# A gated cross-attention kernel: position bias and mask are summed on GpSimd ahead of the scores, and the mask matmuls leave TensorE

## Chip, cores and metric

The kernel runs on one core of one Trainium2 chip. The metric is the device time of one launch in microseconds; the lower the better. The inputs lie in the chip's HBM when it starts, and the output is written there.

## What is computed

Two Flamingo layers follow each other on 8 sequences of 128 tokens with 512 features. The change concerns the first attention only:

```python
# first attention, per sequence b: 32 heads of 128, x is the layer-normed input
x = rmsnorm(hidden_states, ln_weight)
h_q, h_k, h_v = x @ w_q.T, ctx @ w_k.T, ctx @ w_v.T        # split into 32 heads
score = einsum('bqhd,bkhd->bhqk', h_q, h_k)
score = score + position_bias[None]                        # one 128x128 bias per head
score = where(mask, score, -inf)
score = softmax(score); score = where(mask, score, 0)
attn  = einsum('bhqk,bkhd->bqhd', score, h_v)
out   = hidden_states + attn @ w_out.T
```

Then follow a feed-forward layer whose three weight matrices are first quantized to NF4 and dequantized, a second attention (32 heads of 16), and a feed-forward layer with 4-bit integer weights. Each is added to the running x with a gate tanh(g).

## The kernel before

The program is written engine by engine: each of the five engines has its own instruction list, in an order written out by hand, and semaphores connect them. A setup phase normalizes and transposes the inputs and turns the mask into `maskneg`, a bf16 tensor of 128 x 1024 with 0 or -1e30 (128 queries, 8 sequences of 128 keys). Then comes `attention0_phase` (L487), a loop over 8 groups of 4 heads.

**TensorE** in one group (L882 and before): `scores(0)` for head 0; the value projection `values(b)` of all four heads for 8 sequences; then for h = 1, 2, 3: query projection in two halves, first half of the key projection, `transpose_probs(h-1)` (L859), second half of the key projection, `weigh_values(h-1)` (L866), `scores(h)` (L847). Then the output projection of heads 0 and 1, `project_out(0, t)` for 8 sequences t, the projections for the next group's head 0 with the transposes and weighting of head 3 in between, and `project_out(1, t)`. Every fp32 product of the projections is made of three matmuls of rounded high and low parts (L816 to L818). All projections share four PSUM banks `pj`; a bank is used again when ScalarE has copied it, or VectorE has added it to the output (`s_ev`, `s_oadd`). So `project_out(pair, t)` with t of 4 or more needs the add of t - 4.

**Scores.** A head is scored in two halves of four sequences, one PSUM bank `sc` each. L852 writes the mask into the bank as the product of a bf16 identity with `maskneg` (128x512), then four fp32 matmuls of 128x128 (L854) add the scores on top of it. VectorE reads the bank and adds the head's bias (L742), writing `prob`, a buffer of two heads; it takes the row maxima (L745). ScalarE makes the exponentials with their row sums (L648). VectorE scales by the reciprocal sums (L752 to L757), TensorE transposes (L863), ScalarE copies (L655), TensorE multiplies with the values (L870), ScalarE takes the high part (`a_hi`, L660) and VectorE the low part (`a_lo`, L764).

**Beside it** VectorE and ScalarE dequantize the NF4 weights of the next phase. A chunk of 128x512 needs 15 levels: ScalarE computes a sign (L640), VectorE folds it into the code (L202, for the first level L201), and at the end multiplies by the block maxima (L208). The start of a chunk has L180 to L187. The levels are spread by hand over VectorE's list: 2 and 20 around the values, then 5 or 6 and 2 before each `bias_and_max`, 1 or 2 behind each output add (`add_out`, L767; its instruction is L771). A last part of 384 columns is dequantized ahead of the loop.

**GpSimd** splits the weights (`split`, L571): a cast for the high part (L582), a subtract for the low part (L585), 16 times a group in the order of `SPLITS`; for a query or key weight it first waits until TensorE has read the one before. It also starts the loads of the NF4 chunks (L589).

**SyncE (SP)** loads the weights and, once per group, the bias of its four heads (`bias_sb`, L555 and L556), when the last `bias_and_max` of the group before has read the old one.

Of the kernel before, what the change touches and what calls it, by code (L numbers as in the profile page):

```python
# [59 lines left out]
def nth(per_group, g, n):  # L60


    assert -per_group <= n < per_group
    return g * per_group + (per_group + n + 1)
# [6 lines left out]
def flamingo(nc, x, ctx_in, mask, gains, lnw, pbias, wqk0, wv0, wo0, nf4_src, gq, gs, gz, nibble_shift, wkv1, wq1, wo1, out):  # L71
    stack = ExitStack()
    with stack:
# [17 lines left out]
        M.ident = sb("ident", [P, P], F32)  # L91
        M.ident_b = sb("ident_b", [P, P], BF16)
        M.tg = sb("tg", [P, 4], F32)
# [118 lines left out]
def setup_phase(nc, M, sb, sem, x, ctx_in, mask, gains, lnw, wkv1, wqk0, wv0):  # L212
# [32 lines left out]
    with ExitStack() as local:  # L245
# [38 lines left out]
        @block.gpsimd  # L284
        def _(pool):
            pool.memset(M.ident[:, :], 0.0).then_inc(s_id, 1)
            pool.memset(M.ident_b[:, :], 0.0).then_inc(s_id, 1)
            pool.wait_ge(s_id, 2)
            for t in (M.ident, M.ident_b):
                pool.affine_select(out=t[:, :], in_=t[:, :], compare_op=ALU.not_equal, fill=1.0, base=0,  # L290
                                   pattern=[[-1, P]], channel_multiplier=1).then_inc(s_id, 1)
            pool.wait_ge(s_w, 16)
            for m in range(2):
                pool.tensor_copy(wkv_hi[:, m, :], wkv[:, m, :]).then_inc(s_id, 1)
                pool.wait_ge(s_id, 5 + m)
                pool.tensor_tensor(wkv_lo[:, m, :], wkv[:, m, :], wkv_hi[:, m, :], ALU.subtract).then_inc(s_wsplit, 1)
            for b in range(NB):
                pool.wait_ge(s_gx, b + 1)
                pool.tensor_tensor(M.acc[:, b, :], gated[:, b, :], M.acc[:, b, :], ALU.add).then_inc(s_acc, 1)
            for n in range(KT):  # L300
                pool.wait_ge(s_first_hi, n + 1)
                pool.tensor_tensor(first[n][1], first[n][2], first[n][0], ALU.subtract).then_inc(s_first_vlo, 1)
# [88 lines left out]
        def _(pe):  # L391
# [11 lines left out]

            pe.wait_ge(s_id, 4)
            for t in range(NB):
# [45 lines left out]
def attention0_phase(nc, M, sb, sem, pbias, wqk0, wv0, wo0, nf4_src):  # L451
# [10 lines left out]
    s_oadd = sem("s_oadd")  # L462
    s_score = sem("s_score")
    s_biased = sem("s_biased")
    s_max = sem("s_max")
# [26 lines left out]
    with ExitStack() as local:  # L492
# [37 lines left out]
        def _(sp):  # L530
# [17 lines left out]
            for i in range(2):  # L548
                sp.sem_inc(s_raw_v[i], 16 * (KT // 2))
            sp.dma_start(nraw[:, GH - 1, 0:NFTAIL], nf4_src[:, tail]).then_inc(s_tin, 16)  # L550
            with sp.Fori(0, GROUPS) as g:
                load_qk(g, 1)
                load_o(g, 0)
                load_o(g, 1)
                sp.wait_ge(s_biased, nth(2 * GH, g, -1))  # L555
                sp.dma_start(bias_sb[:, :, :], pbias[g]).then_inc(s_bias, 16)  # L556
                load_qk(g, 2)
                load_v(g, 0)
                load_v(g, 1)
                load_qk(g, 3)  # L560
                load_o(g, 2)
                load_o(g, 3)
                load_qk(g, GH)
                load_v(g, 2)
                load_v(g, 3)
            sp.wait_ge(s_ktwice, 16 * 4)

        @block.gpsimd
        def _(pool):
# [17 lines left out]
            def load_nf4(g, c):  # L587
                pool.wait_ge(s_nout[c], nth(16, g, -1))
                pool.dma_start(nraw[:, c, :], nf4_src[:, bass.ts(g * GH + c, NFC)]).then_inc(s_nin[c], 16)  # L589

            pool.sem_inc(s_whi, N_SP)
            pool.sem_inc(s_wlo, N_SP)  # L592
            with pool.Fori(0, GROUPS) as g:
                for n, (m, i) in enumerate(SPLITS):
                    if n < GH:
                        load_nf4(g, n)
                    split(g, m, i)

        @block.scalar
# [99 lines left out]
        def _(dve):  # L699
# [15 lines left out]
            with dve.Fori(0, GROUPS) as g:  # L715
# [22 lines left out]
                def bias_and_max(h):  # L738
                    for j in range(2):
                        part = prob[:, h % 2, half(j)].rearrange("p (b k) -> p b k", b=QUAD)  # L740
                        dve.wait_ge(s_score, nth(2 * GH, g, 2 * h + j))
                        dve.tensor_tensor(part, M.sc[j][:, :].rearrange("p (b k) -> p b k", b=QUAD),  # L742
                                          bias_sb[:, h:h + 1, :].broadcast_to([P, QUAD, S]), ALU.add).then_inc(s_biased, 1)
                        dve.wait_ge(s_biased, nth(2 * GH, g, 2 * h + j))
                        dve.tensor_reduce(nmax[:, h % 2, QUAD * j:QUAD * (j + 1)], part, AX.X, ALU.max,  # L745
                                          negate=True).then_inc(s_max, 1)
# [26 lines left out]

                dve.wait_ge(s_bias, g * 16 + 16)
                bias_and_max(0)
# [24 lines left out]
        def _(pe):  # L800
# [36 lines left out]
            with pe.Fori(0, GROUPS) as g:  # L837
# [9 lines left out]
                def scores(h):  # L847

                    pe.wait_ge(s_ev, nth(N_EV, g, ev_at["k", h, 1] if h else ev_at["k", GH, 1] - N_EV))
                    for j in range(2):  # L850
                        pe.wait_ge(s_biased, nth(2 * GH, g, 2 * h + j - 2))
                        pe.matmul(M.sc[j][:, :], M.ident_b[:, :], M.maskneg[:, half(j)], start=True, stop=False)  # L852
                        for b in range(QUAD * j, QUAD * (j + 1)):
                            mm = pe.matmul(M.sc[j][:, in_half(b)], qT[:, tile(b)], kT[:, tile(b)], start=False,  # L854
                                           stop=(b % QUAD == QUAD - 1))
                        mm.then_inc(s_score, 1)
# [848 lines left out]
```

## Time and profile before

| | us |
|---|---|
| median of 3 runs | 1616.21 |
| lowest, highest | 1613.5, 1616.36 |
| the profiled execution: its span, first to last instruction | 1611.1 |
| TensorE matmuls busy in the span | 1498.7 (93%) |
| TensorE weight loads busy | 1232.2 (76%) |
| VectorE busy | 1193.7 (74%) |
| ScalarE busy | 838.8 (52%) |
| GpSimd busy | 449.8 (28%) |

The page gives no time of the profiled execution other than its span; what lies around it is seen from the median. The attention loop fills the stretch from about 69 to 965 us, 112 us a group. Lines named L... are lines of the kernel before. PE is TensorE, PEld its weight loads, DVE VectorE, ACT ScalarE, POOL GpSimd, SP SyncE. Busy time of TensorE is the union of instructions that overlap in its pipeline, so the distance between two starts, not a duration, tells what one costs in a stream.

### The profile page before, as it was taken

To read this page: it belongs to the slowest core of one execution; us is meant where nothing else is said; L and a number is where in the kernel's file an instruction comes from. 1 tells how busy PE (TensorE), PEld (TensorE's weight loads), DVE (VectorE), ACT (ScalarE), POOL (GpSimd) and SP (SyncE) were. 2 spreads that over 40 slices of the span, in tenths; PEclk is the share of its full clock that TensorE was granted. 3 is DMA by queue.
4 is the path that set the end of the run, shared out by engine and by line. 5 is a ranking of instruction groups with operands and counts; after the bars stand their busy time and mean duration, and the time that the engine had idled before them with its cause. 6 is when DMAs were issued, how large, how long until landed. Compare 5 with 4: busy or idle time off the path is not lost. (4 is left out here: it accounts for less than half of the span.)

```text
span 1611.1 us, 25958 instructions
## 1 busy us (share of the span) xinstructions
PE 1498.7 (93%) x7452; PEld 1232.2 (76%) x7484; DVE 1193.7 (74%) x2342; ACT 838.8 (52%) x1949; POOL 449.8 (28%) x425
## 2 busy tenths in 40 slices
PE   4879999999999999999999996999988999699999
PEld 3657887878878888878788885888767788477777
DVE  7588788798888888887997977222554886878843
ACT  5276475575665664764755754231324897133221
POOL 4322332333143243223332420000015554033300
PEclk8899999999999999999999997999999999899999
DMA  4411310301212112103003103120003442133201
GB/s 166 175 38 41 99 46 20 111 33 61 70 52 77 41 46 85 54 25 111 33 27 104 39 7 111 59 76 1 1 9 105 101 97 62 42 112 101 64 14 40
DMA packets 72637, 102.91 MB, mean 64 GB/s; under 512 B 13648, under 2 KB 39632, under 8 KB 72528
## 3 DMA queue, kind: packets, MB, share of 16 engines
q1 hardware_dynamic: 63920, 84.73, 17.0%
q0 software_dynamic: 2560, 8.39, 1.8%
q10 hardware_dynamic: 6080, 8.98, 1.5%
q14 instruction: 56, 0.46, 0.1%
q8 instruction: 21, 0.34, 0.1%
HBM read 86.15 MB, written 13.83 MB: 62 GB/s over the span
## 5 line engine op out<-in xcount | busy, mean ns | idle before, releaser
L202 DVE SCALAR_TENSOR_TENSOR ncode<-nsign,ncode 128x512 f32<-128x512 bf16 (+1 forms) x462 | 373.5, 808 | 60.7 <-ACT nsign L640 29.8
L640 ACT ACTIVATE nsign<-nnorm 128x512 bf16<-128x512 f32 x480 | 285.2, 626 | 69.2 <-DVE ncode L202 62.1
L1624 PE MATMUL pj<-xT_hi,wT_hi 128*128 128x512 f32 x352 | 142.6, 405 | 15.2 <-DVE wT_lo L1528 7.9
L582 POOL CAST qk_hi<-raw_qk 128x512 fp32r<-128x512 f32 x64 | 47.9, 748 | 383.7 <-PE pj L818 369.7
L1626 PE MATMUL pj<-xT_hi,wT_lo 128*128 128x512 f32 x352 | 139.6, 396 | 0.0
L1625 PE MATMUL pj<-xT_lo,wT_hi 128*128 128x512 f32 x352 | 139.1, 395 | 0.0
L648 ACT ACTIVATE prob<-prob,nmax 128x128 f32<-128x128 f32 x256 | 99.3, 389 | 52.1 <-DVE nmax L745 52.1
L816 PE MATMUL pj<-cT_hi,qk_hi 128*128 128x512 f32 x264 | 111.0, 420 | 0.2 <-ACT V L612 0.2
L771 DVE SCALAR_TENSOR_TENSOR acc<-pj,tg,acc 128x512 f32<-128x512 f32 x128 | 93.3, 745 | 21.7 <-PE pj L818 21.7
L816 PE MATMUL pj<-v_hi,cT_hi 128*128 128x512 f32 x256 | 102.7, 401 | 6.5 <-ACT V L612 6.5
L816 PE MATMUL pj<-xT_hi,qk_hi 128*128 128x512 f32 x264 | 105.1, 398 | 2.5 <-POOLq L592 1.8
L818 PE MATMUL pj<-cT_hi,qk_lo 128*128 128x512 f32 x264 | 107.1, 406 | 0.0
L817 PE MATMUL pj<-cT_lo,qk_hi 128*128 128x512 f32 x264 | 106.9, 405 | 0.0
L1546 DVE TENSOR_TENSOR hT<-pj,silu 128x512 f32 (+1 forms) x44 | 30.3, 689 | 103.1 <-PE pj L1626 100.4
L818 PE MATMUL pj<-xT_hi,qk_lo 128*128 128x512 f32 x264 | 103.8, 393 | 0.0
L817 PE MATMUL pj<-xT_lo,qk_hi 128*128 128x512 f32 x264 | 103.0, 390 | 0.0
L817 PE MATMUL pj<-v_lo,cT_hi 128*128 128x512 f32 x256 | 101.8, 398 | 0.0
L818 PE MATMUL pj<-v_hi,cT_lo 128*128 128x512 f32 x256 | 101.8, 398 | 0.0
L816 PE MATMUL pj<-o_hi,a_hi 128*128 128x512 f32 x256 | 100.4, 392 | 0.0
L818 PE MATMUL pj<-o_hi,a_lo 128*128 128x512 f32 x256 | 99.7, 389 | 0.0
L817 PE MATMUL pj<-o_lo,a_hi 128*128 128x512 f32 x256 | 99.6, 389 | 0.0
L1624 PEld LDWEIGHTS pj<-xT_hi,wT_hi 128*128 128x128 f32 x352 | 66.6, 189 | 39.5 <-DVE wT_lo L1528 11.5
(216 smaller groups left out, 3598.3 us busy)
## 6 DMA issues: line engine op xcount, KB each, us to landing
raw_qk<-in_wqk SPq DMA_DIRECT2D x32, 512.0 KB, 4.3
nraw<-in_nf_src POOLq DMA_DIRECT2D x32, 256.0 KB, 4.1
raw_o<-in_wo SPq DMA_DIRECT2D x32, 256.0 KB, 2.7
raw_v<-in_wv SPq DMA_DIRECT2D x32, 256.0 KB, 4.1
nf_dq<-nraw ACTq DMA_DIRECT2D x32, 256.0 KB, 2.2
raw<-nf_dq SPq DMA_DIRECT2D x32, 256.0 KB, 3.2
raw_first<-in_gq SPq DMA_DIRECT2D x18, 256.0 KB, 2.7
k1d_hi<-k_dram SPq DMA_DIRECT2D x32, 128.0 KB, 2.8
```

What stands on the lines that cost most here:

```text
L202: return dve.scalar_tensor_tensor(code, sign, float(NF4_CODE[k + 1]), code, op0=ALU.min, op1=ALU.max)
L582: pool.tensor_copy(dst, src).then_inc(s_whi, 1)
L640: act.activation(nsign[:, k % 4, :], nnorm[:, c % 2, :], ACT.Sign, bias=-nf4_threshold(lev)).then_inc(s_nsign, 1)
L648: e = act.activation(prob[:, h % 2, tile(b)], prob[:, h % 2, tile(b)], ACT.Exp, bias=nmax[:, h % 2, b:b + 1], accum_out=rsum[:, h % 2, b:b ...
L771: dve.scalar_tensor_tensor(M.acc[:, t, :], M.pj[n % 4][:, :], M.tg[:, 0:1], M.acc[:, t, :], op0=ALU.mult, op1=ALU.add).then_inc(s_oadd, 1)
L816: pe.matmul(bank, w, m, start=first, stop=False)
L817: pe.matmul(bank, w, ml, start=False, stop=False)
L818: return pe.matmul(bank, wl, m, start=False, stop=last)
L1546: dve.tensor_tensor(hT[:, t, half(j)], M.pj[2 * j + 1][:, :], silu[:, j, :], ALU.mult).then_inc(s_h, 1)
L1624: pe.matmul(bank, hi, M.xT_hi[:, k, half(j)], start=(k == 0), stop=False)
L1625: pe.matmul(bank, hi, M.xT_lo[:, k, half(j)], start=False, stop=False)
L1626: mm = pe.matmul(bank, lo, M.xT_hi[:, k, half(j)], start=False, stop=(k == KT - 1))
```

## The change

GpSimd gets a function `seed`. For each half of a head it adds the broadcast bias and `maskneg` and writes the sum into `prob`, as soon as the transposes of the head that used this half of `prob` before are done. It runs once before the loop for head 0, and then behind each key split: seed 1, 2, 3 behind the key split of their head, and seed 0 of the next group behind the last key split. VectorE's first step adds the scores to what lies in `prob`, in place. The mask matmul and the bf16 identity are gone, and each score matmul stands for itself. The bias of the next group is loaded at the end of the group, when seed 3 is done, and the first one ahead of the loop. The host pads the bias by one group of zeros, as the last group seeds and loads once too often.

```diff
@@ setup, GpSimd
-            pool.memset(M.ident_b[:, :], 0.0).then_inc(s_id, 1)
-            for t in (M.ident, M.ident_b):
-                pool.affine_select(out=t[:, :], in_=t[:, :], compare_op=ALU.not_equal, fill=1.0, base=0,
-                                   pattern=[[-1, P]], channel_multiplier=1).then_inc(s_id, 1)
+            pool.affine_select(out=M.ident[:, :], in_=M.ident[:, :], compare_op=ALU.not_equal, fill=1.0, base=0,
+                               pattern=[[-1, P]], channel_multiplier=1).then_inc(s_id, 1)
@@ attention0_phase, SyncE
+            sp.dma_start(bias_sb[:, :, :], pbias[0]).then_inc(s_bias, 16)
             with sp.Fori(0, GROUPS) as g:
                 load_qk(g, 1)
                 load_o(g, 0)
                 load_o(g, 1)
-                sp.wait_ge(s_biased, nth(2 * GH, g, -1))
-                sp.dma_start(bias_sb[:, :, :], pbias[g]).then_inc(s_bias, 16)
                 load_qk(g, 2)
...
                 load_v(g, 2)
                 load_v(g, 3)
+                sp.wait_ge(s_seeded, nth(2 * GH, g, 2 * 3 + 1))
+                sp.dma_start(bias_sb[:, :, :], pbias[g + 1]).then_inc(s_bias, 16)
@@ attention0_phase, GpSimd
+            def seed(g, h):
+                if h == 0:
+                    pool.wait_ge(s_bias, g * 16 + 16)
+                for j in range(2):
+                    pool.wait_ge(s_pT, nth(2 * GH, g, 2 * h + j - 4))
+                    pool.tensor_tensor(prob[:, h % 2, half(j)].rearrange("p (b k) -> p b k", b=QUAD),
+                                       bias_sb[:, h:h + 1, :].broadcast_to([P, QUAD, S]),
+                                       M.maskneg[:, half(j)].rearrange("p (b k) -> p b k", b=QUAD),
+                                       ALU.add).then_inc(s_seeded, 1)
+
+            pool.sem_inc(s_seeded, 2 * GH)
+            pool.wait_ge(s_pT, 2 * GH)
+            seed(0, 0)
             with pool.Fori(0, GROUPS) as g:
                 for n, (m, i) in enumerate(SPLITS):
                     if n < GH:
                         load_nf4(g, n)
                     split(g, m, i)
+                    if m == "k":
+                        seed(g if i < GH else g + 1, i % GH)
@@ attention0_phase, VectorE, bias_and_max
+                        dve.wait_ge(s_seeded, nth(2 * GH, g, 2 * h + j))
                         dve.wait_ge(s_score, nth(2 * GH, g, 2 * h + j))
                         dve.tensor_tensor(part, M.sc[j][:, :].rearrange("p (b k) -> p b k", b=QUAD),
-                                          bias_sb[:, h:h + 1, :].broadcast_to([P, QUAD, S]), ALU.add).then_inc(s_biased, 1)
+                                          part, ALU.add).then_inc(s_biased, 1)
...
-                dve.wait_ge(s_bias, g * 16 + 16)
                 bias_and_max(0)
@@ attention0_phase, TensorE, scores
-                        pe.matmul(M.sc[j][:, :], M.ident_b[:, :], M.maskneg[:, half(j)], start=True, stop=False)
                         for b in range(QUAD * j, QUAD * (j + 1)):
-                            mm = pe.matmul(M.sc[j][:, in_half(b)], qT[:, tile(b)], kT[:, tile(b)], start=False,
-                                           stop=(b % QUAD == QUAD - 1))
+                            mm = pe.matmul(M.sc[j][:, in_half(b)], qT[:, tile(b)], kT[:, tile(b)], start=True, stop=True)
```

Two places show what moves. The first is TensorE between the weighted values of head 0 and the next projection; `sc` is the score bank. Before:

```order
276 L870 MATMUL tp<-probT,V 128x128 x8
277 L849 REGISTER_ALU
278 L852 MATMUL sc<-maskneg,ident_b 128x512
279 L854 MATMUL sc<-kT,qT 128x128 x4
280 L852 MATMUL sc<-maskneg,ident_b 128x512
281 L854 MATMUL sc<-kT,qT 128x128 x4
282 L812 REGISTER_ALU
```

And in the changed program:

```order
274 L882 MATMUL tp<-probT,V 128x128 x8
275 L863 REGISTER_ALU
276 L867 MATMUL sc<-kT,qT 128x128 x8
277 L826 REGISTER_ALU
278 L837 REGISTER_ALU
```

Two matmuls per head are gone and nothing else stands in their place.

The second is GpSimd in the middle of a group, from the key split of head 2 to the value split behind it. Before:

```order
55 L579 REGISTER_ALU
56 L582 CAST qk_hi<-raw_qk 128x512
57 L583 REGISTER_ALU
58 L585 TENSOR_TENSOR qk_lo<-raw_qk,qk_hi 128x512
59 L582 CAST v_hi<-raw_v 128x512
60 L583 REGISTER_ALU
61 L585 TENSOR_TENSOR v_lo<-raw_v,v_hi 128x512
```

And in the changed program:

```order
58 L578 REGISTER_ALU
59 L581 CAST qk_hi<-raw_qk 128x512
60 L582 REGISTER_ALU
61 L584 TENSOR_TENSOR qk_lo<-raw_qk,qk_hi 128x512
62 L594 REGISTER_ALU
63 L595 TENSOR_TENSOR prob<-bias_sb,maskneg 128x512
64 L594 REGISTER_ALU
65 L595 TENSOR_TENSOR prob<-bias_sb,maskneg 128x512
66 L581 CAST v_hi<-raw_v 128x512
67 L582 REGISTER_ALU
68 L584 TENSOR_TENSOR v_lo<-raw_v,v_hi 128x512
```

The two halves of a seed stand between the key split and the value split, which moves back behind them. The same happens behind the other three key splits of a group.

## Rows read from the trace of the kernel before

**Rows 1.** Windows: us, busy (count) per engine, PEclk, DMA share, GB/s; one group
```profile
517.00:629.00 112.00, 109.63 (x548) 91.75 (x551) 95.73 (x168) 69.20 (x165) 36.45 (x36) 0.98 0.18 58
```
**Rows 2.** Waits of TensorE, 180 to 850 us: total, times, longest
```profile
PE tp L863 <- DVE prob L757: 12.0, 12, 1.6
```
**Rows 3.** Waits of VectorE, 519 to 581 us
```profile
DVE acc L771 <- PE pj L818: 2.7, 1, 2.7
DVE prob L742 <- issue: 1.0, 1, 1.0
...
DVE rsum L752 <- ACT prob L648: 0.4, 1, 0.4
```
**Rows 4.** Groups of instructions: count, busy us, mean ns, idle us before them
```profile
L202 DVE SCALAR_TENSOR_TENSOR ncode<-nsign,ncode 128x512 f32<-128x512 bf16 (+1 forms) x462 | 373.5, 808 | 60.7 <-ACT nsign L640 29.8
...
L585 POOL TENSOR_TENSOR qk_lo<-raw_qk,qk_hi 128x512 fp32r<-128x512 f32 x64 | 90.0, 1406 | 11.6 <-POOL qk_hi L582 11.4 <-DMA nf_dq<-nraw 0.2
...
L582 POOL CAST qk_hi<-raw_qk 128x512 fp32r<-128x512 f32 x64 | 47.9, 748 | 383.7 <-PE pj L818 369.7 <-DMA raw_qk<-in_wqk 14.0
...
L742 DVE TENSOR_TENSOR prob<-sc,bias_sb 128x512 f32<-128x512 f32 x64 | 43.7, 683 | 7.4 <-issue 7.1 <-DVE nraw L208 0.3
```
**Rows 5.** Timeline of TensorE, scores of head 1: start us, us, instruction
```profile
568.29 0.38 PE L852 MATMUL sc<-maskneg,ident_b 128*128 128x512 bf16 x1
568.51 1.05 PE L854 MATMUL sc<-kT,qT 128*128 128x128 f32 x8
```
**Rows 6.** Timeline of GpSimd and VectorE from 519 us: key split, output adds
```profile
519.09 1.29 POOL L585 TENSOR_TENSOR qk_lo<-raw_qk,qk_hi 128x512 fp32r<-128x512 f32 x1 [0.18 <-POOL qk_hi L582]
...
530.37 1.65 DVE L208 TENSOR_TENSOR nraw<-ncode,nabs 128x512 f32<-128x512 f32 x1
531.94 0.74 DVE L771 SCALAR_TENSOR_TENSOR acc<-pj,tg,acc 128x512 f32<-128x512 f32 x1
```
**Rows 7.** Timeline, 565 to 573 us: levels beside the key split of head 2, bias add of head 1
```profile
565.62 4.40 DVE L202 SCALAR_TENSOR_TENSOR ncode<-nsign,ncode 128x512 f32<-128x512 bf16 x4
...
572.53 0.69 DVE L742 TENSOR_TENSOR prob<-sc,bias_sb 128x512 f32<-128x512 f32 x1
```
**Rows 8.** Timeline of VectorE, scaling of head 1, both halves
```profile
576.07 3.36 DVE L757 TENSOR_SCALAR prob<-prob,rsum 128x128 f32<-128x128 f32 x4
...
579.75 0.87 DVE L757 TENSOR_SCALAR prob<-prob,rsum 128x128 f32<-128x128 f32 x4
```
**Rows 9.** Timeline, head 2: levels beside its value split, transposes
```profile
588.86 2.45 DVE L202 SCALAR_TENSOR_TENSOR ncode<-nsign,ncode 128x512 f32<-128x512 bf16 x2
...
597.84 1.14 PE L863 MATMUL tp<-ident,prob 128*128 128x128 f32 x8
```
**Rows 10.** Timeline, 605 to 611 us: levels, output adds 0 to 3, projection 4
```profile
605.94 1.48 DVE L202 SCALAR_TENSOR_TENSOR ncode<-nsign,ncode 128x512 f32<-128x512 bf16 x2
...
609.98 2.72 DVE L771 SCALAR_TENSOR_TENSOR acc<-pj,tg,acc 128x512 f32<-128x512 f32 x4
...
611.09 0.39 PE L816 MATMUL pj<-o_hi,a_hi 128*128 128x512 f32 x1
```
**Rows 11.** Timeline of TensorE, transposes of head 1, both halves
```profile
579.49 0.66 PE L863 MATMUL tp<-ident,prob 128*128 128x128 f32 x4 [1.61 <-DVE prob L757]
580.68 0.90 PE L863 MATMUL tp<-ident,prob 128*128 128x128 f32 x4 [0.54 <-DVE prob L757]
```
**Rows 12.** Windows of 4.6 us behind those transposes, two of eight groups
```profile
692.80:697.40 4.60, 4.60 (x16) 3.69 (x17) 4.12 (x7) 1.70 (x3) 0.00 (x0) 0.63 0.00 0
805.10:809.70 4.60, 4.60 (x28) 4.07 (x29) 4.12 (x7) 2.62 (x6) 0.94 (x1) 1.00 0.00 0
```
**Rows 13.** Timeline of the start: last NF4 part, first value projection
```profile
72.85 12.82 DVE L202 SCALAR_TENSOR_TENSOR ncode<-nsign,ncode 128x384 f32<-128x384 bf16 x14
...
88.79 0.80 PE L816 MATMUL pj<-v_hi,cT_hi 128*128 128x512 f32 x1 [6.50 <-ACT V L612]
```
**Rows 14.** DMA issues: KB each, median us to landing
```profile
bias_sb<-in_pbias SPq DMA_DIRECT2D x8, 256.0 KB, 3.9
```

More of the change, by code:

```diff
@@ L91, in flamingo @@
         M.ident = sb("ident", [P, P], F32)
-        M.ident_b = sb("ident_b", [P, P], BF16)
         M.tg = sb("tg", [P, 4], F32)
@@ L286, in _ @@
             pool.memset(M.ident[:, :], 0.0).then_inc(s_id, 1)
-            pool.memset(M.ident_b[:, :], 0.0).then_inc(s_id, 1)
-            pool.wait_ge(s_id, 2)
-            for t in (M.ident, M.ident_b):
-                pool.affine_select(out=t[:, :], in_=t[:, :], compare_op=ALU.not_equal, fill=1.0, base=0,
-                                   pattern=[[-1, P]], channel_multiplier=1).then_inc(s_id, 1)
+            pool.wait_ge(s_id, 1)
+            pool.affine_select(out=M.ident[:, :], in_=M.ident[:, :], compare_op=ALU.not_equal, fill=1.0, base=0,
+                               pattern=[[-1, P]], channel_multiplier=1).then_inc(s_id, 1)
             pool.wait_ge(s_w, 16)
@@ L294, in _ @@
                 pool.tensor_copy(wkv_hi[:, m, :], wkv[:, m, :]).then_inc(s_id, 1)
-                pool.wait_ge(s_id, 5 + m)
+                pool.wait_ge(s_id, 3 + m)
                 pool.tensor_tensor(wkv_lo[:, m, :], wkv[:, m, :], wkv_hi[:, m, :], ALU.subtract).then_inc(s_wsplit, 1)
@@ L402, in transposed @@
                 mm.then_inc(s_tr, 1)
-            pe.wait_ge(s_id, 4)
+            pe.wait_ge(s_id, 2)
             for t in range(NB):
@@ L463, in attention0_phase @@
     s_score = sem("s_score")
+    s_seeded = sem("s_seeded")
     s_biased = sem("s_biased")
@@ L1684 @@
         "gains": np.concatenate([a["g_xattn"], a["g_ffn"]]), "lnw": a["L0_xattn_ln_weight"],
-        "pbias": a["L0_xattn_position_bias"].reshape(GROUPS, GH, S, S).transpose(0, 2, 1, 3),
+        "pbias": np.pad(a["L0_xattn_position_bias"].reshape(GROUPS, GH, S, S).transpose(0, 2, 1, 3),
+                        ((0, 1), (0, 0), (0, 0), (0, 0))),
         "wqk0": np.pad(np.stack([by_head(a["L0_xattn_w_q"]), by_head(a["L0_xattn_w_k"])], 2)
```

## The prediction

> **What bounds the kernel now.** I read the windows first, one group of four heads at a time. A group takes 112 us and TensorE shows 109.63 of it busy, VectorE 95.73 [rows 1]. Taken alone this says that TensorE is the bound and that every matmul removed is won. The view of the waits corrects it. From 180 to 850 us TensorE waits for one thing only, VectorE's normalized probabilities, twelve times, 12.0 us: twice in each of six groups [rows 2]. So once per group VectorE is late. Then VectorE's own waits, between the first output add of a head pair (519.5 us) and that late place (581 us): 2.7 us at its start, for a matmul, and then only 1.0, 1.0 and 0.4 us that are not for TensorE (the last two rows stand for three) [rows 3]. In those 61 of 112 us VectorE's queue is the bound; TensorE has slack and gives it back as the wait at the transposes of head 1. In the other 51 us TensorE leads, but not by much, as the steps below show.
>
> The second thing to see is what GpSimd does to VectorE. The NF4 level step (L202) has a mean of 808 ns. Two undisturbed ones take 1.48 us [rows 10], 0.68 for the last and so 0.80 from start to start; where one GpSimd subtract is in the way, two take 2.45 us [rows 4, 9]. So one GpSimd TENSOR_TENSOR costs that stream about 0.97 us. The scaling by the row sums (L757) takes 0.87 us for four when alone and 3.36 us while GpSimd splits weights [rows 8]. The add that reads PSUM and one SBUF tensor (L742, 683 ns) does not stretch, nor does the output add L771 (0.74 us) [rows 4, 6].
>
> **What the change removes.** 64 mask matmuls. One is shown with 0.38 us, but they are pipelined: the next score matmul starts 568.51 - 568.29 = 0.22 us (to three digits 0.216) after the mask's start [rows 5]. So 64 of them are 13.8 us of TensorE's queue, 1.73 us a group. The Trainium skill ("TensorE: Matmul & The Clock Gate", Back-to-back issue gap) gives about 131 ns for one of N=512 in a stream of weight loads and matmuls; by that the masks would be worth 8.4 us at most. The row gives 216 ns, and the sum goes by it.
>
> Where do they count? Heads 0 and 1 are scored inside VectorE's 61 us: their 0.86 us become waiting. Head 2 is scored while the path runs from the weighted values over ScalarE's copy, VectorE's low part, two levels, bias, exp and scaling to the transposes of head 2, which are met with TensorE's second half following the first without slack [rows 9]: nothing again. Head 3 is scored before the first output projections, and there projection 4 needs add 0. That add begins at 609.98, lasts 0.74 (the row of four) and ends at 610.72; projection 4 starts at 611.09 [rows 10]. So 0.37 of its 0.43 us can be won before VectorE is the bound there too. Without any cost the change would win 8 x 0.37 = 3 us, not 13.8.
>
> **What it adds.** 66 GpSimd adds of 128x512 (two before the loop, eight a group). The nearest row is L585, two fp32 SBUF inputs: 1406 ns mean, 1.29 when undisturbed [rows 4, 6]. With a bf16 mask and a broadcast bias I take the same, 1.3 alone and 1.5 in company: 66 x 1.45 = 95 us more on GpSimd, which is idle two thirds of the time, so its own queue can take them. The semaphore it waits on (the transposes two heads earlier) is always there before. What counts is what VectorE loses. L742 reads the seeded buffer in place of the bias: one PSUM and one SBUF input as before, costed at nothing. I follow each pair of seeds through one group, always one VectorE instruction getting in between two of GpSimd's:
> - Head 1, behind the key split that begins its subtract at 519.09 [rows 6]. Four levels lie there between output adds; the adds are untouched, three of the levels wait: +1.5 us. The delay moves VectorE off the split of the output weights, where the dequantizing product now takes 1.65 instead of 0.69 us [rows 6], so about 0.8 is left.
> - Head 2, between its key split and the value split. VectorE has six levels there; each seed holds one and pushes the value split onto the last two: the bias add moves from 572.53 to about 575.7, of which 2.4 us is this pair's [rows 7]. But then the scaling of head 1 comes after the splits which now stretch it to 3.36 us, and gives 2.3 us back [rows 8]. Together with head 1's, the second half of the probabilities is ready 0.9 us later. Bounds: 0 if all is given back, 3.9 if nothing is (four seeds at 0.97). I take 0.9, as the splits are paced by TensorE and the order there is fixed.
> - Head 3, behind its key split: two levels wait for the two seeds, but the value split made one of them wait already (2.45 us) [rows 9]; +0.3 us, and the scaling with its own split is a little worse placed: the transposes of head 2 come 0.35 us later (0 to 1.9).
> - Head 0 of the next group, in front of the bias add of head 3: the two levels of 1.48 us [rows 10] become 2.45, +0.97 us. Add 0 then ends at 611.7, projection 4 was ready at 610.66 without its masks; it starts 0.6 us later than before (-0.37 to 1.6).
> - The clock. After the wait at head 1's transposes the granted clock is at half (1.2 GHz) for part of the next 4.6 us in five of eight groups, mean 0.63, and at full in three [rows 12]; (1 - 0.63) x 4.6 = 1.7 us of work is lost where it falls. TensorE's pause of 1.61 + 0.54 us [rows 11] grows by 0.86 + 0.9. I expect the half clock in all eight: 3 x 1.7 = 5.1 us (0 to 5.1).
> - The start. Seed 0 waits for its bias load (3.9 us to landing, in the median [rows 14]) and stands ahead of the first split. Fourteen small levels there take 12.82 us, and TensorE waits 6.50 us for what comes behind them [rows 13]. Two pairs more, at 0.8 us a seed, less what falls ahead of the levels: +2.5; with head 2's in that group 3.3 us (1 to 6).
>
> The bias load moves in SP's queue behind the wait for head 3's seed. What queues behind it is the next group's first weights, which GpSimd may not split before TensorE has projected the last head's queries, and the load itself has one head's projections, 36 matmuls of 0.23 us and more, to land before the next seed 0, against 3.9 us in the median [rows 14]. Nothing is charged; with that cover gone it would be some 4 us a group. Dropping the bf16 identity in the setup wins nothing, since the first transposes wait for a load.
>
> **Sum:** 3.3 (start and first group) + 7 x 0.9 (path to head 1's transposes) + 5.1 (clock) + 8 x 0.35 + 8 x 0.6 = 22.3 us. The profiled span is 1611.1 us, the runs' median 1616.21, 5.1 above it, which I keep: 1611.1 + 22.3 + 5.1 = **1638.5 us**, 1.4% slower. Lower ends of all terms: 1 + 0 + 0 + 0 - 3 = -2, 1614 us.
>
> The Trainium skill says the same of the cause ("SBUF — State Buffer", Who interferes with whom): a VectorE instruction with two SBUF inputs, or in a two-port mode, and a GpSimd instruction that reads SBUF exclude each other, and the second waits for the whole of the first. The trace agrees (0.97 us for one 1.3 us subtract), and it is the rule that speaks against this change.
>
> **Rivals.**
> 1. *TensorE is the bound after all.* 98% busy speaks for it, the 12 waits and the 2.4 us of idle in VectorE's 61 us against it. All masks count: 1616.2 - 13.8 = 1602 us. It decides if the seeds fall beside VectorE's PSUM work and VectorE comes to head 1's transposes 0.9 us earlier than now. Chance 0.10.
> 2. *The seeds are absorbed* by VectorE's idle places and by the splits moving apart; only the bound of head 3 is left, -3 to +3 us: 1613 to 1619. Chance 0.10.
> 3. *Nothing is given back.* Every seed costs its 0.97 us on VectorE's path: 7.8 a group, less 0.37, and 8 groups: 59 us, 1675. It needs the scaling to stay beside the splits. Against it: both move with TensorE. Chance 0.15.
> 4. *GpSimd's queue becomes late.* The seed waits for the bias load or sits ahead of a split that TensorE needs; the splits behind it come 3 us later. Against it: 369.7 us of the idle time ahead of its query and key casts end with TensorE, whose reading has to be done first [rows 4], so inside the loop it is early; only the start is in question, with no such wait ahead of it: two seeds and a load, 1.5 + 1.5 + 3.9 less what runs beside, some 5 us on top, 1643. Chance 0.05, and it lies in the range.
>
> That the masks are not gone is excluded by the order of the new program.
>
> **How the numbers follow.** The forecast has 0.60. Its own range is 1624 to 1652. A measurement of this kernel tells about 0.2%, 3.2 us, from no change. Faster: rival 1, 0.10. Same: rival 2, 0.10. Slower: the forecast, rivals 3 and 4, 0.80. Rival 1 and the upper half of rival 3 are left out, so the range is 1613 to 1660.
>
> **What would show it.** Right: 64 mask matmuls gone; TensorE's waits for the scaled probabilities grow from 1 us each on the mean to over 1.5; a new wait of about 1 us a group for the output add; L202's mean at 870 ns or more, L742 still at 683; the seeds at 1.3 to 1.8 us; a group at 114 to 115 us. Wrong: groups under 112 us; L202's mean unchanged; seeds much longer than 1.8 us; or VectorE waiting for seeds.

## The result, and the profile after

The changed kernel takes 1650.58 us (median of 4 runs, 1648.53 to 1650.99); the kernel before, on the same chip, 1615.53 us (1613.5 to 1616.36). The ratio is 1.0214, 95% interval [1.02, 1.0228]: slower by 35 us. The profiled span grew from 1611.1 to 1648.8 us, by 37.7.

Windows of the changed kernel, one row for each of two groups of four heads (us, busy and count of TensorE, its weight loads, VectorE, ScalarE, GpSimd; granted clock, DMA share, GB/s), answering to [rows 1]:

```profile
484.35:600.54 116.19, 110.13 (x544) 91.61 (x545) 100.56 (x169) 69.17 (x166) 49.52 (x44) 0.97 0.17 57
600.54:716.49 115.95, 109.94 (x545) 91.50 (x545) 100.66 (x169) 69.20 (x166) 49.02 (x44) 0.97 0.18 57
```

A group takes 116.0 us instead of 112. GpSimd has 13 us more in it, and VectorE 5 with the same number of instructions: they take longer. Groups of instructions (count, busy us, mean ns, idle us before them), answering to [rows 4]:

```profile
L201 DVE SCALAR_TENSOR_TENSOR ncode<-nsign,ncode 128x512 f32<-128x512 bf16 (+1 forms) x462 | 422.3, 914 | 48.8 <-ACT nsign L654 16.7
...
L595 POOL TENSOR_TENSOR prob<-bias_sb,maskneg 128x512 f32<-128x512 f32 x66 | 96.6, 1484 | 24.6 <-DMA bias_sb<-in_pbias 24.6
```

The level step went from 808 to 914 ns: 462 x 0.106 = 49 us of VectorE's time for 66 GpSimd instructions, 0.74 us for each. That counts in the splits that the seeds have moved onto other levels, and nothing that is given back elsewhere. The 66 cost 96.6 us of GpSimd, against the 95 of the forecast. Waits of TensorE, 180 to 870 us (total, times, longest), answering to [rows 2]:

```profile
PE tp L875 <- DVE prob L772: 30.6, 12, 4.7
PE pj L830 <- DVE acc L786: 5.0, 6, 0.8
```

The old wait grew from 12.0 to 30.6 us in six groups, and a second one is new: the output projection waits 0.8 us in each of the six groups for the first output add.

**Where the 37.7 us lie.** I cut each group at three events that both kernels have: the second half of head 1's transposes (T1), the second half of head 2's (T2), and the first output add of the second head pair (A). Starts of these instructions, in us:

```
                          before                        after                       sum of the difference
start to first T1         133.46                        136.93                      +3.5
A to next T1 (x7)         60.87 to 61.19, mean 61.02    63.71 to 63.88, mean 63.74  +19.1
T1 to T2 (x8)             16.07 to 17.65, mean 17.04    17.40 to 18.08, mean 17.97  +7.4
T2 to A (x8)              33.53                         34.24                       +5.7
last A to the end         645.89                        647.92                      +2.0
```

Half of the loss is in A to T1. Timeline of VectorE in the changed kernel in that stretch (start us, us), from the first output add (which waits 2.72 us as before [rows 3]) to head 1's scaling:

```profile
652.77 0.75 DVE L786 SCALAR_TENSOR_TENSOR acc<-pj,tg,acc 128x512 f32<-128x512 f32 x1 [2.72 <-PE pj L832]
653.44 2.33 DVE L201 SCALAR_TENSOR_TENSOR ncode<-nsign,ncode 128x512 f32<-128x512 bf16 x2
...
667.74 0.69 DVE L757 TENSOR_TENSOR prob<-sc,prob 128x512 f32<-128x512 f32 x1 [0.92 <-issue]
...
699.65 1.57 DVE L186 TENSOR_TENSOR nnorm<-nraw,nrec 128x512 f32<-128x512 f32 x1
701.13 5.94 DVE L201 SCALAR_TENSOR_TENSOR ncode<-nsign,ncode 128x512 f32<-128x512 bf16 x4
707.00 1.27 DVE L779 TENSOR_TENSOR a_lo<-tp,a_hi 128x512 fp32r<-128x512 f32 x2
708.20 2.38 DVE L201 SCALAR_TENSOR_TENSOR ncode<-nsign,ncode 128x512 f32<-128x512 bf16 x2
710.50 0.68 DVE L757 TENSOR_TENSOR prob<-sc,prob 128x512 f32<-128x512 f32 x1
...
714.02 0.88 DVE L772 TENSOR_SCALAR prob<-prob,rsum 128x128 f32<-128x128 f32 x4
...
715.55 0.87 DVE L772 TENSOR_SCALAR prob<-prob,rsum 128x128 f32<-128x128 f32 x4
```

And GpSimd beside it:

```profile
699.39 1.27 POOL L584 TENSOR_TENSOR qk_lo<-raw_qk,qk_hi 128x512 fp32r<-128x512 f32 x1 [0.18 <-POOL qk_hi L581]
700.62 3.18 POOL L595 TENSOR_TENSOR prob<-bias_sb,maskneg 128x512 f32<-128x512 f32 x2
...
707.68 0.61 POOL L581 CAST qk_hi<-raw_qk 128x512 fp32r<-128x512 f32 x1 [1.16 <-PE pj L832]
708.47 1.55 POOL L584 TENSOR_TENSOR qk_lo<-raw_qk,qk_hi 128x512 fp32r<-128x512 f32 x1 [0.18 <-POOL qk_hi L581]
```

The four levels between the two splits take 5.94 instead of 4.40 us [rows 7]; the scale of the normalized weights (L186) takes 1.57 instead of 0.69; and head 3's query split (GpSimd's at 707.68), which in the kernel before ran into the scaling of head 1 [rows 8], now meets a level ahead of head 1's bias add (the pair at 708.20 is 2.38 instead of 1.47). The instructions that read PSUM are as short as ever: two of a_lo in 1.27, L757 in 0.68. Last, TensorE at T1 (idle before, in brackets), answering to [rows 11]:

```profile
714.95 1.11 PE L875 MATMUL tp<-ident,prob 128*128 128x128 f32 x4 [4.66 <-DVE prob L772]
716.49 1.11 PE L875 MATMUL tp<-ident,prob 128*128 128x128 f32 x4 [0.42 <-DVE prob L772]
```

Its pause is 5.1 us instead of 2.15, and four transposes take 1.11 instead of 0.66 us. The window of 4.6 us behind them has a granted clock of 0.50, the lower level of 1.2 GHz throughout, in seven of the eight groups; in the first group it is 0.63, as in five groups before [rows 12].

### The profile page after: what moved, and what is told of

Same layout as the page of the kernel before. It is cut to its first block and busy times, and to the rows that moved or that the text cites. A ratio compares the mean times of both kernels' runs of the same rounds, so it can differ in the third digit from the quotient of the medians.

```text
span 1648.8 us, 26064 instructions
## 1 busy us (share of the span) xinstructions
PE 1506.5 (91%) x7420; PEld 1234.6 (75%) x7420; DVE 1233.4 (75%) x2342; ACT 838.8 (51%) x1949; POOL 551.8 (33%) x489
## 5 line engine op out<-in xcount | busy, mean ns | idle before, releaser
L201 DVE SCALAR_TENSOR_TENSOR ncode<-nsign,ncode 128x512 f32<-128x512 bf16 (+1 forms) x462 | 422.3, 914 | 48.8 <-ACT nsign L654 16.7
L581 POOL CAST qk_hi<-raw_qk 128x512 fp32r<-128x512 f32 x64 | 40.9, 638 | 344.9 <-PE pj L832 344.3
L595 POOL TENSOR_TENSOR prob<-bias_sb,maskneg 128x512 f32<-128x512 f32 x66 | 96.6, 1484 | 24.6 <-DMA bias_sb<-in_pbias 24.6
```

What stands on the lines that cost most here:

```text
L201: return dve.scalar_tensor_tensor(code, sign, float(NF4_CODE[k + 1]), code, op0=ALU.min, op1=ALU.max)
L581: pool.tensor_copy(dst, src).then_inc(s_whi, 1)
L595: pool.tensor_tensor(prob[:, h % 2, half(j)].rearrange("p (b k) -> p b k", b=QUAD), bias_sb[:, h:h + 1, :].broadcast_to([P, QUAD, S]), M.m ...
```

## The experiments

My theory after the result: GpSimd's reads of SBUF hold VectorE's SBUF instructions, VectorE sets T1 and T2, and removing matmuls gains nothing because TensorE waits there anyway. The rivals: the masks' removal did matter; what costs is something else in the seeds (the queue, the bias load, the semaphores); and, for the size, the seeds' places rather than their number. Ratios are against the kernel before on the same chip.

**1. The masks alone.** The kernel before without its mask matmuls and without seeds. The causal mask is left out.

```
-  pe.matmul(M.sc[j][:, :], M.ident_b[:, :], M.maskneg[:, half(j)], start=True, stop=False)
```

> The kernel before with the mask matmuls left out and no seeds (the mask is left out of the computation). Theory (VectorE's queue is the bound in 61 of 112 us of a group, and only head 3's masks lie on a TensorE path): the stretch from head 2's transposes to the first output add of the second pair is 0.37 us shorter in 8 groups, the one from there to head 1's transposes stays at 61 us, TensorE's pause there grows by 0.9 us; if that pause brings the half clock to all eight groups, 3 x 1.6 us come on top. Sum: 1613 to 1619. Rival (TensorE is the bound): 64 x 0.216 = 13.8 us less, 1602.

1615.46 us, ratio 0.9986 [0.9973, 0.9999]. T2 to A fell by 0.18 us, the others not (A to T1 61.18 to 61.47). The 13.8 us of matmuls are worth 0.14% in the median, 0.27% (4.4 us) by the end of the interval. Where they went is seen in TensorE's timeline at T1:

```profile
579.14 0.66 PE L861 MATMUL tp<-ident,prob 128*128 128x128 f32 x4 [2.46 <-DVE prob L757]
580.33 0.66 PE L861 MATMUL tp<-ident,prob 128*128 128x128 f32 x4 [0.54 <-DVE prob L757]
```

The pause is 2.46 + 0.54 us instead of 1.61 + 0.54 [rows 11]: 0.85 us more, the price of the four mask matmuls of heads 0 and 1 (4 x 0.216). TensorE is done sooner and waits longer for VectorE.

**2. The masks kept in the changed kernel.** Seeds and mask matmuls both, so that the mask is added twice.

```
+  pe.matmul(M.sc[j][:, :], M.ident_b[:, :], M.maskneg[:, half(j)], start=True, stop=False)
```

> The changed kernel with the mask matmuls still in TensorE's list (the mask counts twice, which changes no probability). Theory: the changed kernel is bound by VectorE where the scores are made, also at output projection 4, so the 13.8 us of TensorE work cost nothing: within 3 us of the changed kernel, 1648 to 1654. Rival (the masks' 13.8 us were won and the seeds cost 49): 1662 to 1665.

1650.93 us, ratio 1.0212 [1.0179, 1.0246], the same as the change. In the sum the masks count for nothing here either, within some 5 us. It is not nothing at each place, though: in six of seven groups A to T1 is 64.57 to 64.74 us instead of 63.74, and T1 to T2 is shorter, 17.56 in the mean instead of 17.97; over all groups +3.4 and -3.3 us. In the group that I compared, the query and key splits, which wait for TensorE to read the weights before, start 0.4 to 0.8 us later and so meet the levels elsewhere; and behind T1 the granted clock is 0.68 to 0.71 instead of 0.50 in five groups. That the two nearly cancel was in no expectation.

**3. Seeds that read nothing.** The adds replaced by memsets of the same buffer, with every wait and signal kept (nothing waits for `s_turn`). Bias and mask are left out.

```
-  pool.tensor_tensor(prob[...], bias_sb[...], M.maskneg[...], ALU.add).then_inc(s_seeded, 1)
+  pool.sem_inc(s_turn, 1)
+  pool.memset(prob[:, h % 2, half(j)], 0.0).then_inc(s_seeded, 1)
```

> The changed kernel with each seed's add replaced by a GpSimd memset of the same half of prob (bias and mask are left out). Same places, same semaphores, nothing read from SBUF. Theory (a seed costs because it reads SBUF while VectorE needs two SBUF inputs): VectorE's level step goes back to a mean near 810 ns and the time to 1613 to 1622. Rival (any GpSimd instruction in these places, or the wait for a seed, delays VectorE): 1635 or more. Between them if the memset, which is shorter, also excludes VectorE's scaling.

1620.75 us, ratio 1.0018 [1.0001, 1.0035]. A to T1 is 61.19 us in six of seven groups (61.02 in the mean before), so bias load, queue order and semaphores are not what costs. The groups of instructions:

```profile
L201 DVE SCALAR_TENSOR_TENSOR ncode<-nsign,ncode 128x512 f32<-128x512 bf16 (+1 forms) x462 | 398.1, 862 | 48.8 <-ACT nsign L652 16.9
...
L596 POOL MEMSET prob<- 128x512 f32 x66 | 32.5, 523 | 24.3 <-DMA bias_sb<-in_pbias 24.3
```

The 5 us that remain are in T1 to T2: 18.07 us and a granted clock of 0.63 behind T1 in every group. The level's mean did not go back to 808 ns. That is not the memsets' hold on VectorE: fourteen levels of 128x512 begin while a memset runs and meet no subtract of a split, and each takes 0.69 us, as if alone; in the loop every level that takes longer than that overlaps such a subtract. VectorE and GpSimd at head 1's pair, where the changed kernel takes 2.33 us for the two levels:

```profile
522.53 1.57 DVE L201 SCALAR_TENSOR_TENSOR ncode<-nsign,ncode 128x512 f32<-128x512 bf16 x2
```

```profile
522.70 0.99 POOL L596 MEMSET prob<- 128x512 f32 x2
```

So the longer mean comes from splits that the memsets have moved onto other levels. Moved splits do this without any seed in experiment 9 too, where the mean is 853. And of the 8.2 us by which T1 to T2 grew in all eight groups, some 4.6 (an estimate, 3 x 1.54) are the three groups that had the upper clock before. A memset is also shorter than an add (0.52 against 1.48 us), but its length is not what spares the levels, as those beside it are not held at all.

**4. Every seed twice.** The same add into the same buffer again.

> The changed kernel with every seed's add made twice, the second after the first has ended. 66 of them cost 35 us against the kernel with the masks gone and no seeds (1615.5). Theory (each GpSimd add holds back one two-input instruction of VectorE, and VectorE is the bound): the second 66 cost as much again, 1686 (1676 to 1700). Rival (the first 66 have brought all there is, since VectorE gets its turns in between): 1655 to 1665.

1673.54 us, ratio 1.0342 [1.0317, 1.0367], between the two expectations: 23 us for the second 66 (21 by the ratios, 1.0342 against 1.0214) against 35 for the first. A to T1 grew by another 2.3 us to 66.0, T2 to A stayed (34.12). More GpSimd adds cost more time, but not the same time for each; that this goes by what an add meets and what it pushes is argued, not shown.

**5. Head 2's seeds moved.** Its pair queued behind the second value split and held until head 1's bias add has begun, so that it meets nothing ahead of that.

```
-  if m == "k":
+  if m == "k" and i != 2:
       seed(...)
+  if (m, i) == ("v", 1):
+      pool.wait_ge(s_biased, nth(2 * GH, g, 2 * 1))
+      seed(g, 2)
```

> The changed kernel with head 2's two seeds behind the second value split, waiting until VectorE has biased head 1's first half, so that they fall beside VectorE's work on PSUM. Theory (head 2's pair costs 3.9 us ahead of the bias add of head 1 and gives 2.2 back): the stretch from the first output add of the second pair to head 1's transposes falls from 63.7 to 61.8 us (0.8 of head 1's pair stays), 8 x 1.9 = 15 us: 1635. Rival (the number of seeds counts, not their place): 1650 as before.

1650.19 us, ratio 1.0204 [1.0171, 1.0236]: a miss of 15 us. The timeline of VectorE there shows the first half of the theory right and the gain lost 4 us later:

```profile
707.81 0.68 DVE L760 TENSOR_TENSOR prob<-sc,prob 128x512 f32<-128x512 f32 x1
...
711.53 2.24 DVE L775 TENSOR_SCALAR prob<-prob,rsum 128x128 f32<-128x128 f32 x4
...
713.89 1.07 DVE L772 TENSOR_TENSOR rsum<-rsum,rowany 128x4 f32<-128x4 f32 x1
```

The bias add of head 1 came 2.7 us earlier (707.81 instead of 710.50; 2.5 us earlier counted from A). But the seeds (708.65, 2.28 us for two) pushed head 3's query split and the value split behind it to 710.88 to 714.9, onto the scaling: 2.24 us for four instead of 0.88, and 1.07 for the small multiplication instead of 0.16. A to T1 is 63.38 to 63.95, in the mean 63.73, where the changed kernel has 63.74.

**6. All seeds moved.** Heads 0 and 1 ahead of head 1's key split, 2 as above, 3 behind the third value split: the places where VectorE seemed to have room. The seed ahead of the loop is gone too.

```
-  pool.wait_ge(s_pT, 2 * GH)
-  seed(0, 0)
...
+  if (m, i) == ("k", 1):
+      seed(g, 0)
+      seed(g, 1)
...
+  if (m, i) == ("v", 2):
+      seed(g, 3)
```

> The changed kernel with all seeds in other places: heads 0 and 1 in front of the first key split of a group (VectorE is idle there for some 6 us a group), head 2 behind the second value split as in the last one, head 3 behind the third value split (behind head 1's transposes, where VectorE later waits 1.7 us). The number of seeds is unchanged. Theory (a seed costs where it meets VectorE's two-input work on a path, and nothing where VectorE idles): output projection 4 waits for nothing, the stretch behind it is 33.35 us again; only head 2's pair is left in VectorE's 61 us, which become 61.8 to 62.5; half clock in all groups. 1622 to 1632. Rival (only the number counts): 1650.

1653.65 us, ratio 1.0224 [1.0199, 1.0249], another miss, of over 20 us. In the loop it is no worse than the changed kernel (A to T1 63.43 us in the mean instead of 63.74, T1 to T2 18.20 instead of 17.97), but its first T1 comes 3.7 us later, and that is more than the whole difference of the two spans (3.0 us). Why the gain in the loop stayed away is seen in one group. The four seeds back to back ran from 648.82 for 4.51 us. VectorE beside them:

```profile
650.79 3.10 DVE L201 SCALAR_TENSOR_TENSOR ncode<-nsign,ncode 128x512 f32<-128x512 bf16 x1 [1.93 <-ACT nsign L659]
653.81 1.28 DVE L784 TENSOR_TENSOR a_lo<-tp,a_hi 128x512 fp32r<-128x512 f32 x2
```

One level waited for more than one seed, 3.10 us instead of 0.69, and behind it a_lo of head 3, which the next output projections need. I take it that the idle time of VectorE was no slack because its next instruction was on the path; no run shows this apart.

**7. Two NF4 levels moved in the kernel before**, from ahead of T1 to behind it, on VectorE and ScalarE alike (VectorE's half is shown).

```
-  nf4_levels(20)
+  nf4_levels(18)
...
-  nf4_levels(6 if h == 2 else 5)
+  nf4_levels(8 if h == 2 else 5)
```

> The kernel before with two of the 20 NF4 levels of a group that stand around the values moved behind head 1's transposes, on VectorE and ScalarE alike; nothing else is changed. Theory (VectorE's queue is the bound only from the first output add of the second pair to head 1's transposes, and has 1.7 us of idle time behind them): two levels at 0.8 us leave the 61 us, TensorE's pause of 2.1 us falls under 0.6 and the half clock (five groups at 1.6 us) goes: 8 x 1.6 + 5 x 1.6 = 21 us less, 1596. If the pause is too long still for the clock: 1603. Rival (TensorE is the bound, the pause is a by-product): 1614 to 1617.

1611.05 us, ratio 0.9965 [0.9951, 0.9979]. Better than both kernels, but 5 us and not 20: A to T1 is 60.27 in four of seven groups and 60.87 in three, 0.5 less in the mean of the two values than 61.02, where two levels take 1.48 [rows 10]. The pause ahead of the first half of T1 is gone in four groups and 0.38 us in three, but ahead of the second half it is 1.44 us in all seven, which without the moved levels it was in four of them: the scaling still stands beside the splits.

**8. The same two levels moved, with the seeds of experiment 6.**

> The moved seeds and the two moved levels together. Theory: VectorE's part falls by 1.6 us a group, and with the pause at 2.1 + 0.9 + 1 - 1.6 = 2.4 us the half clock stays in most groups: 13 us under the kernel with the moved seeds, 1609 to 1619; so the masks' removal is worth less than what its seeds cost, and the kernel before with the two levels moved stays ahead. Rival (with VectorE relieved the 13.8 us of masks are won): 1590 or less.

1643.25 us, ratio 1.0165 [1.0142, 1.0189], 10 us better than experiment 6 and 30 over what I expected. A to T1 fell to 60.9 to 61.5, but T1 to T2 is 18.15 to 18.52 and T2 to A up to 36.04.

**9. The kernel before with its splits held.** If GpSimd beside the scaling is what makes T1 late, the kernel before must gain from taking its own splits away from there. Head 3's query split and the value split behind it now wait for T1.

```
+  if (m, i) == ("q", 3):
+      pool.wait_ge(s_pT, nth(2 * GH, g, 2 * 1 + 1))
```

> The kernel before, with one wait more: GpSimd's fourth query split (and the value split queued behind it) waits for the second half of head 1's transposes, so that these splits no longer run beside the scaling of head 1 (3.36 us for four there, 0.87 when alone). My theory (VectorE sets head 1's transposes, and GpSimd's reads of SBUF are what stretches it): the stretch from the first output add to these transposes goes from 61.0 to 58.5-59.2 us, TensorE's pause there all but ends and with it the half clock: 8 x (2.1 + 1.0) = 25 us at most, 1591 to 1600, less what the splits cost where they now land. Rival (TensorE or the next wait holds the time, or the held splits only stretch the levels and the scaling of head 2 behind): the stretch shortens but the following 51 us grow by as much, 1611 to 1618.

1604.15 us (1601.66 to 1606.9), ratio 0.9935 [0.9911, 0.9959]: faster than both kernels, with every instruction of the kernel before and one wait more. The timeline of VectorE (scaling) and TensorE (T1):

```profile
570.86 0.88 DVE L759 TENSOR_SCALAR prob<-prob,rsum 128x128 f32<-128x128 f32 x4
...
572.40 0.88 DVE L759 TENSOR_SCALAR prob<-prob,rsum 128x128 f32<-128x128 f32 x4
...
575.46 5.33 DVE L202 SCALAR_TENSOR_TENSOR ncode<-nsign,ncode 128x512 f32<-128x512 bf16 x4
```

```profile
572.57 0.60 PE L865 MATMUL tp<-ident,prob 128*128 128x128 f32 x4
573.34 0.65 PE L865 MATMUL tp<-ident,prob 128*128 128x128 f32 x4 [0.17 <-DVE prob L759]
```

and the window of 4.6 us behind T1, alike in all eight groups:

```profile
573.34:577.94 4.60, 4.60 (x28) 4.05 (x29) 4.32 (x5) 3.50 (x8) 3.32 (x4) 1.00 0.00 0
```

The scaling is 0.88 instead of 3.36 [rows 8], TensorE's pause 0.17 instead of 2.15 in this group [rows 11] and 0.12 to 0.30 in seven of the eight, and the clock stays at its upper level. A to T1 is 59.03 in the mean, 2.0 less, 13.9 us in seven. The rest of the gain was paid back: T1 to T2 is 17.47 in every group, 0.4 over the mean before, as the held splits now stretch the levels behind T1 (5.33 us for four), 3.4 us in all; and the last stretch of the program is 1.9 longer. -13.9 + 3.4 - 0.4 (start) + 1.9 = -9.0, the difference of the spans (1602.0 against 1611.1). The time lies between my theory (1591 to 1600) and its rival (1611 to 1618), nearer to the theory.

**10. The same, and one level moved behind T1.**

> The run with the held splits, and one NF4 level moved from ahead of head 1's transposes to behind them, on VectorE and ScalarE alike (0.81 us less ahead, as much more behind). My theory: if holding the splits has already emptied TensorE's pause there, this gives nothing (within 3 us of the run with held splits); if a pause of 0.5 us or more is left, up to 8 x 0.8 = 6 us less. Rival (the splits only re-land behind the transposes): 3 to 8 us slower than the run with held splits alone, as one level more meets them there.

1616.14 us, ratio 1.0 [0.9986, 1.0013], 12 us slower than experiment 9 and worse than the rival's 3 to 8. Timeline of TensorE, the transposes of head 2:

```profile
597.25 0.66 PE L865 MATMUL tp<-ident,prob 128*128 128x128 f32 x4 [1.12 <-DVE prob L759]
598.79 0.66 PE L865 MATMUL tp<-ident,prob 128*128 128x128 f32 x4 [0.88 <-DVE prob L759]
```

The pause went over from T1 to T2 (T1 to T2 is 18.43 instead of 17.47), and behind it seven matmuls of the group shown run at the slow spacing (0.43 us from start to start instead of 0.23). Five groups have 35.1 instead of 33.53 from T2 to A, and these are the five in which the granted clock of the 4.6 us behind T2 is 0.63; in the other three it is 1.00, with the same pause. One level, 0.7 us, decides here whether T1 or T2 has the pause. The profiled execution is the slowest of the ten (1619.61 us).

**11. The changed kernel with its splits held**, the same two lines.

> The changed kernel with the same hold of the fourth query split and the value split behind it. In the changed kernel the scaling of head 1 is already undisturbed (0.88 and 0.87), so the hold can free only the one level of 1.60 us just ahead of the bias add of head 1: my theory gives 0.8 us a group, 7 x 0.8 = 6 us, 1643 to 1648, and no more, far from what it gives the kernel before. Rival (the splits' place is what cost the 37 us, not the seeds): 1625 or less. Third: the splits and the seeds of head 3 pile up behind the transposes, 1651 to 1665.

1646.94 us, ratio 1.0195 [1.0173, 1.0217]. This is where my theory had it. A to T1 fell by 0.9 us to 62.8, as expected for the one level freed; T1 to T2 rose to as much as 19.37. What won 11 us in the kernel before wins 4 here by the medians, and nothing that is clear of noise by the ratios (1.0195 against 1.0214): in the changed kernel the seeds already keep these splits off the scaling, and cost more than that is worth.

## Why the prediction was right, and where it was off

It forecast 1638.5 us in 1613 to 1660, slower with a chance of 0.8. Sign and mechanism held, the size was 12 us short.

- *VectorE bounds, TensorE waits* (A to T1), and so the masks are worth almost nothing: right, shown in the kernel before (experiment 1, with the pause at T1 longer by the masks' price); in the changed one it holds for the sum alone (experiment 2). At head 3 the masks gave 0.18 us a group and not 0.37. Rival 1 (1602 us) fell.
- *66 seeds of 1.45 us*: 1.46. *The seed's queue, bias load and semaphores cost nothing*: right (experiment 3). Rival 4 fell, except for the start, which was in the sum.
- *Start and first group 3.3*: 3.5. The fourteen small levels went from 12.82 [rows 13] to 14.79.
- *Clock 5.1 and head 3's pair 2.8, together 7.9 us of T1 to T2*: 7.4. The clock fell as said in every group, but in seven of them to 0.50 and not 0.63, which was not in the sum; at the prediction's own price that is an estimate of (0.63 - 0.50) x 4.6 = 0.6 us more in each. So the sum of the two terms came out, in part by luck, and what head 3's pair costs by itself stays open.
- *Output projection 8 x 0.6*: 8 x 0.71 = 5.7, with the new wait (0.8 us) seen.
- ***7 x 0.9 for the path to head 1's transposes***: this term was mis-sized; it is 7 x 2.7 = 19.1, and 12.8 of the missing us are here. Of its three parts, in the group shown: *head 1's pair leaves 0.8*, measured 0.76 (first output add to bias add of head 0: 14.97 against 14.21). *The scaling gives 2.3 back*: 2.16 (bias add to T1: 5.99 against 8.15, the scaling undisturbed in both halves). *Head 2's pair costs 2.4*: 3.94 (from 38.82 to 42.76 between the bias adds). There the levels take 3.55 us more (27 of them, 24.78 against 21.23) and L186 0.88, less 0.38 for a small step (L182 before) that is now undisturbed. I had counted the two seeds and what they push; but head 3's query split, pushed by nobody, also came to lie on VectorE's path ahead of the bias add as that moved later. It even starts 0.9 us sooner behind A than before (54.9 against 55.8 us), since TensorE has four mask matmuls less ahead of it; but with the masks kept (experiment 2) it meets levels all the same. The very shift that took splits off the scaling put one onto a level, and I booked only the gain.
- Not in the sum: +2.0 us from the last A to the end, in code that the change does not touch. The variants with no seeds or with other ones have 646.9 to 649.1 there, experiment 1 with no seed 648.7. So it is not the seeds' doing; the 645.9 of before is the lowest of all. 0.9 us of it is there 20 us behind A, where TensorE waits 8.48 and then 0.53 us for the load of `raw` instead of 8.35 once; what sets the rest stays open.
- The offset of 5.1 us from the profiled span to the median was 4.4 for the kernel before in these runs and 1.8 for the changed one, so the medians differ by 35.05 and the spans by 37.7. In all executions whose own span is on record, of every kernel here, the time lies 1.6 to 2.5 us above that span. So the profiled execution of the kernel before was itself, by an estimate, 4.4 - 1.7 = 2.7 us shorter than the median, and about as much of the 37.7 us is not the change's.
- Its signs: L202's mean of 870 ns or more is 914, L742's 683 is 682, the seeds are 1.48 us, the new wait is 0.8 us for about 1; a group takes 116.0 us and not 114 to 115, by the term above.
- Rival 3 (nothing given back, 1675) was too dear by its missing give-backs, rival 2 (absorbed) too cheap. Both held part of the truth: the splits do move apart, and only part is given back.
- *Always one VectorE instruction in between two of GpSimd's* held for pairs (2.33 for two levels, 5.94 for four) and not for four adds back to back, where one level took 3.10 us (experiment 6). The Trainium skill ("SBUF — State Buffer", Who interferes with whom) has the second of two such instructions wait for the whole of the first; the trace agrees for the pairs, while with one add of 4.51 / 4 = 1.13 us to wait for, a level would be done in 1.13 + 0.69 = 1.82 us. It took 3.10, and the measurement decides.

What is shown: reads of SBUF by GpSimd, not the presence of seeds, cost the time (1650.6 against 1620.8 us with memsets, beside which no level is held); removing the masks alone wins nothing that is clear of noise (experiment 1); two splits moved away from the scaling win 2.0 us per group up to T1. Only argued: why experiments 4, 5, 6 and 8 come out where they do within some us; for 5 and 6 I read it from one group's rows each, for 8 from the stretches alone.

## What to carry to other kernels

Before moving work to an idle GpSimd, list what VectorE does in the same microseconds. A 128x512 add with SBUF inputs cost VectorE's levels 0.74 us on the mean here, and the kernel 35 / 66 = 0.53 us, though GpSimd had time for it, while VectorE work that reads PSUM went on untouched; and removing matmuls wins nothing as long as TensorE's next event waits for VectorE. Follow the displaced instructions on both sides until they meet something: a gain read at one place (the scaling) was paid for at another in nearly every variant. And look first at what GpSimd already does beside the critical VectorE instruction: one wait for a semaphore that exists already won 11 us (0.65%), more than moving two levels did (5 us).

## What was not expected of the hardware

- One NF4 level (0.69 us alone) took 3.10 us beside four back-to-back GpSimd adds of 1.13 us.
- Two seeds (fp32 broadcast bias, bf16 mask, 128x512) take 2.28 us beside VectorE's bias add and maximum, and 3.18 beside the levels: GpSimd loses too.
- The granted clock behind a pause does not follow from the pause's length alone. Over the 4.6 us behind T1: pauses of 0.12 to 0.30 us, 1.00 in seven groups (experiment 9); 4.66 to 4.71 + 0.42 us, 0.50 in seven (the changed kernel). Between them the same pause has both levels behind it: 1.6 + 0.54 us, 0.63 in two groups of the kernel before and 1.00 in one; 0.4 + 1.45 us, 0.63 in two of its groups and 1.00 in two; 2.46 + 0.54 us, 0.63 in three groups and 1.00 in two (experiment 1). What else decides is not shown here; it makes 1.5 us a group (T1 to T2 of 17.6 or 16.1).
